# Last 256 output rows split into two single row blocks, the final column blocks multiplied the other way round, and x centred ahead of its matmuls

## The diff under test

The 256 last rows become two blocks of 128 rows (`single`), each with its own PSUM banks, loaded one after the other in loads of 24, 24, 16 and 18, 14, 10, 8, 6, 4, 2, 2 column blocks (one column block of one row block is 64 KB). Within a single block, even column blocks add up in the upper half of `acc1` and odd ones in the lower half; a matmul with two identities stacked (`fold`) turns the copy back and adds the halves. The last two loads of the second block (four column blocks) are multiplied with the adjacency stationary (128 x 128) and x_drop moving (64 columns), straight into `z1`. x_drop is centred on VectorE before the first matmul, where before the turning back multiplied with a centring matrix. The square of a single block is summed by ScalarE itself (`accum_out`).

```diff
-NARROW_LOADS = [8, 8, 8, 8, 8, 8, 4, 4, 4, 2, 2]
+SINGLE_LOADS = [[24, 24, 16], [18, 14, 10, 8, 6, 4, 2, 2]]
+DIRECT = [0, 2]
...
+        def multiply_single(pe, i, slot, blocks, first, end):
+            for b in range(blocks):
+                h = b % 2
+                last = nc.tensor.matmul(acc1[i][h * D:(h + 1) * D, 0:P], xd[:, first + b, :],
+                                        adj_ring[:, slot, b * P:(b + 1) * P],
+                                        start=(first + b < 2), stop=(first + b >= end - 2))
+            last.then_inc(tile_used, 1)
+        def multiply_direct(pe, i, slot, blocks, first):
+            for b in range(blocks):
+                last = nc.tensor.matmul(z1[i][:, 0:D], adj_ring[:, slot, b * P:(b + 1) * P], xd[:, first + b, :],
+                                        start=False, stop=(first + b == ROWS - 1))
+            return last
+        def fold_back(pe, i):
+            pe.wait_ge(acc1_copied, i + 1)
+            return nc.tensor.matmul(z1[i][:, 0:D], aggT1[i][:, :], fold[:, :], start=False, stop=(DIRECT[i] == 0))
...
-            pe.wait_ge(xd_ready, XPARTS)
+            pe.wait_ge(xd_ready, 1)
...
-            turn_back(pe, LOOPED, WIDE)
-            for blocks in NARROW_LOADS:
...
-            turn_back(pe, LOOPED + 1, NARROW)
+            for i in range(2):
+                first = 0
+                moved = len(SINGLE_LOADS[i]) - DIRECT[i]
+                end = sum(SINGLE_LOADS[i][:moved])
+                for k, blocks in enumerate(SINGLE_LOADS[i][:moved]):
+                    pe.wait_ge(adj_loaded[n % SLOTS], (n // SLOTS + 1) * 16)
+                    multiply_single(pe, i, n % SLOTS, blocks, first, end)
+                    first += blocks
+                    n += 1
+                    if k == 0:
+                        if i == 0:
+                            turn_back(pe, LOOPED, WIDE)
+                        else:
+                            fold_back(pe, 0).then_inc(z1_ready, 1)
+            for k, blocks in enumerate(SINGLE_LOADS[1][moved:]):
+                if k == DIRECT[1] - 1:
+                    fold_back(pe, 1)
+                pe.wait_ge(adj_loaded[n % SLOTS], (n // SLOTS + 1) * 16)
+                last = multiply_direct(pe, 1, n % SLOTS, blocks, first)
+                first += blocks
+                n += 1
+            last.then_inc(z1_ready, 1)
...
+        def act_single(act, i, loads):
+            act.wait_ge(tile_used, loads)
+            nc.scalar.copy(aggT1[i][:, :], acc1[i][:, 0:P]).then_inc(acc1_copied, 1)
+            act.wait_ge(z1_ready, i + 1)
+            nc.scalar.activation(sq1[i][:, :], z1[i][:, 0:D], ACT.Square,
+                                 accum_out=sq_sum1[i][:, :]).then_inc(sq1_summed, 1)
...
+            dve.wait_ge(dropped, XPARTS)
+            nc.vector.tensor_reduce(xd_sum[:, :], xd[:, :, :], AX.X, ALU.add).then_inc(xd_summed, 1)
+            dve.wait_ge(xd_summed, 1)
+            nc.vector.scalar_tensor_tensor(xd[:, :, :], xd_sum[:, :].unsqueeze(2).to_broadcast([P, ROWS, D]),
+                                           -1.0 / D, xd[:, :, :], ALU.mult, ALU.add).then_inc(xd_ready, 1)
```

More of the change, by code:

```diff
@@ L33 @@
 ROUNDS = LOOPED * TILES // SLOTS
-NARROW = P
-WIDE = HALF - NARROW
-NARROW_LOADS = [8, 8, 8, 8, 8, 8, 4, 4, 4, 2, 2]
+WIDE = 3 * P
+WIDE_CB = 2 * WIDE // P
+WIDE_ROW0 = LOOPED * CB
+SINGLE_ROW = [WIDE_ROW0 + WIDE_CB, WIDE_ROW0 + WIDE_CB + 1]
+SINGLE_LOADS = [[24, 24, 16], [18, 14, 10, 8, 6, 4, 2, 2]]
+DIRECT = [0, 2]
+LOADS = [LOOPED * TILES + TILES, LOOPED * TILES + TILES + len(SINGLE_LOADS[0])]
 XPARTS = 4
@@ L40, with build @@
 EPS = 1e-5
-def build(nc, x, adj_tiles, adj_wide, adj_narrow, u, out):
+def build(nc, x, adj_tiles, adj_wide, adj_single, u, out):
     f32 = mybir.dt.float32
@@ L59, in sem, with bank @@
             return ctx.enter_context(nc.semaphore(name))
+        def bank(name):
+            return ctx.enter_context(nc.psum_tensor(name, [P, HALF], f32))
         adj_ring = sb("adj_ring", [P, SLOTS, TB * CHUNK])
@@ L66, in build @@
         ident = sb("ident", [P, P])
-        centre = sb("centre", [P, P])
+        fold = sb("fold", [P, D])
         eps = sb("eps", [P, 1])
         x_sum = sb("x_sum", [P, ROWS])
+        xd_sum = sb("xd_sum", [P, ROWS])
         aggT = sb("aggT", [P, HALF])
@@ L75, in build @@
         y = sb("y", [P, CB, D])
-        acc = ctx.enter_context(nc.psum_tensor("acc", [P, HALF], f32))
-        z = ctx.enter_context(nc.psum_tensor("z", [P, CB, D], f32))
-        z_flat = z[:, :, :].rearrange("p b d -> p (b d)")
+        aggT1 = [sb(f"aggT1_{i}", [P, P]) for i in range(2)]
+        sq1 = [sb(f"sq1_{i}", [P, D]) for i in range(2)]
+        sq_sum1 = [sb(f"sq_sum1_{i}", [P, 1]) for i in range(2)]
+        std1 = [sb(f"std1_{i}", [P, 1]) for i in range(2)]
+        rstd1 = [sb(f"rstd1_{i}", [P, 1]) for i in range(2)]
+        y1 = [sb(f"y1_{i}", [P, D]) for i in range(2)]
+        acc = bank("acc")
+        z = bank("z")
+        acc1 = [bank(f"acc1_{i}") for i in range(2)]
+        z1 = [bank(f"z1_{i}") for i in range(2)]
         x_loaded = [sem(f"x_loaded{i}") for i in range(XPARTS)]
@@ L83, in build @@
         mask_ready = sem("mask_ready")
+        dropped = sem("dropped")
+        xd_summed = sem("xd_summed")
         xd_ready = sem("xd_ready")
@@ L86, in build @@
         ident_zero = sem("ident_zero")
-        blocks_set = sem("blocks_set")
         eps_ready = sem("eps_ready")
         ident_ready = sem("ident_ready")
-        centre_ready = sem("centre_ready")
+        fold_ready = sem("fold_ready")
         acc_copied = sem("acc_copied")
@@ L97, in build @@
         z_begin = sem("z_begin")
+        acc1_copied = sem("acc1_copied")
+        z1_ready = sem("z1_ready")
+        sq1_summed = sem("sq1_summed")
+        std1_ready = sem("std1_ready")
+        rstd1_ready = sem("rstd1_ready")
+        y1_ready = sem("y1_ready")
         out_stored = sem("out_stored")
+        last_stored = sem("last_stored")
         block = ctx.enter_context(nc.Block())
@@ L119, in _ @@
                 n += 1
-            first = 0
-            for blocks in NARROW_LOADS:
[L122 to L128, removed]
+            at = 0
+            for i in range(2):
+                for blocks in SINGLE_LOADS[i]:
+                    sp.wait_ge(tile_used, n - SLOTS + 1)
+                    size = blocks * P
+                    sp.dma_start(adj_ring[:, n % SLOTS, 0:size],
+                                 adj_single[at:at + P * size].rearrange("(p c) -> p c", p=P)
+                                 ).then_inc(adj_loaded[n % SLOTS], 16)
+                    at += P * size
+                    n += 1
         @block.gpsimd
@@ L149, in start_z @@
             pe.wait_ge(z_begin, section + 1)
-            nc.tensor.matmul(z_flat[:, 0:2 * width // P * D], ident[:, :],
-                             xc_flat[:, bass.ds(row0 * D, 2 * width // P * D)], start=True, stop=False)
+            nc.tensor.matmul(z[:, 0:width], ident[:, :], xc_flat[:, bass.ds(row0 * D, width)],
+                             start=True, stop=False)
         def turn_back(pe, section, width):
@@ L156, in turn_back @@
             for k in range(width // P):
-                last = nc.tensor.matmul(z_flat[:, k * P:(k + 1) * P], aggT[:, k * P:(k + 1) * P], centre[:, :],
+                last = nc.tensor.matmul(z[:, k * P:(k + 1) * P], aggT[:, k * P:(k + 1) * P], ident[:, :],
                                         start=False, stop=(k == width // P - 1))
             last.then_inc(z_ready, 1)
+        def multiply_single(pe, i, slot, blocks, first, end):
[13 more added lines that the diff above has]
+            return nc.tensor.matmul(z1[i][:, 0:D], aggT1[i][:, :], fold[:, :], start=False, stop=(DIRECT[i] == 0))
         @block.tensor
@@ L163, in _ @@
             pe.wait_ge(ident_ready, 1)
-            pe.wait_ge(centre_ready, 1)
-            pe.wait_ge(xd_ready, XPARTS)
+            pe.wait_ge(fold_ready, 1)
+            pe.wait_ge(xd_ready, 1)
             with pe.Fori(0, LOOPED) as g:
@@ L175, in _ @@
                 pe.wait_ge(adj_loaded[n % SLOTS], (n // SLOTS + 1) * 16)
-                if t == TILES - 1:
-                    start_z(pe, LOOPED, LOOPED * CB, WIDE)
+                if t == TILES - 2:
+                    start_z(pe, LOOPED, WIDE_ROW0, WIDE)
+                    for i in range(2):
+                        nc.tensor.matmul(z1[i][:, 0:D], ident[:, :], xc[:, SINGLE_ROW[i], :], start=True, stop=False)
                 multiply(pe, n % SLOTS, TB, t * TB, WIDE)
                 n += 1
-            turn_back(pe, LOOPED, WIDE)
[L181 to L184, removed]
+            for i in range(2):
+                first = 0
[14 more added lines that the diff above has]
+                    fold_back(pe, 1)
                 pe.wait_ge(adj_loaded[n % SLOTS], (n // SLOTS + 1) * 16)
-                multiply(pe, n % SLOTS, blocks, first, NARROW)
+                last = multiply_direct(pe, 1, n % SLOTS, blocks, first)
```

(53 more changed lines are left out.)

## The computation

```python
# x: (8192, 64) f32, adj: (8192, 8192) f32, u: (8192, 64) f32
keep   = (u >= 0.1).astype(x.dtype)
x_drop = x * keep / 0.9
z      = x + jnp.matmul(adj, x_drop)
m = jnp.mean(z, axis=-1, keepdims=True)
v = jnp.var(z, axis=-1, keepdims=True)
return (z - m) / jnp.sqrt(v + 1e-5)
```

## The kernel as it stood

| what | value |
|---|---|
| time, median of 3 runs | 655.07 us (655.01 to 655.12) |
| span of the profiled execution (its own time is not given apart from the three) | 653.2 us |
| TensorE matmul busy | 487.2 us, 75% of the span |
| share of the chain that ended last: DMA / PE | 86% / 11% |
| DMA over the span | 421 GB/s; 427 to 431 in most slices |
| DMA from 630 to 635, 635 to 640, 640 to 645 us | 421, 414, 405 GB/s |
| reduction of x over 64 (L246), centring of x (L250) on VectorE | 4.41 us, 4.42 us |
| last copy, square, sum, square root, reciprocal, product begin at | 648.92, 649.76, 650.07, 650.39, 650.72, 650.92 us |
| last store issued at | 651.24 us |

### One profiled run, no edit

How to read it: one execution, slowest core, us unless ns; L and a number is a source line. 1 busy time by engine, 2 the same in 40 slices (tenths; PEclk the granted TensorE clock), 3 DMA queues, 4 the chain that set the end, 5 groups by cost and what they waited for, 6 DMA issues and landing times.

```text
span 653.2 us, 5501 instructions
## 1 busy us (share of the span) xinstructions
PE 487.2 (75%) x2386; PEld 161.2 (25%) x2386; DVE 30.2 (5%) x43; ACT 30.5 (5%) x41; POOL 0.7 (0%) x6
## 2 busy tenths in 40 slices
PE   0867777776787777777787677877778777787786
PEld 0212222222221222222232222222123122232255
DVE  5500000000000000000000000000000000000000
ACT  0000001000020001000010000100001000010000
POOL 0000000000000000000000000000000000000000
PEclk9999999999999999999999999999999999999999
DMA  8999999999999999999999999999999999999995
GB/s 339 429 427 426 430 425 430 428 428 429 427 428 428 428 428 428 430 426 429 428 427 430 427 429 427 429 430 427 429 428 427 431 427 428 425 428 425 426 420 227
DMA packets 22471, 274.84 MB, mean 421 GB/s; under 512 B 2496, under 2 KB 2752, under 8 KB 5312
## 3 DMA queue, kind: packets, MB, share of 16 engines
q1 hardware_dynamic: 21168, 272.64, 98.4%
q10 hardware_dynamic: 1296, 2.10, 0.8%
HBM read 272.63 MB, written 2.10 MB: 421 GB/s over the span
## 4 chain that ended last, share of the span: by engine, by line
DMA 86%; PE 11%; SPq 1%; issue 1%; ACT 0%; DVE 0%; ACTq 0%
DMA adj_ring<-adj_tiles 77%; PE acc L142 9%; DMA adj_ring<-adj_wide 8%; DMA adj_ring<-adj_narrow 2%; PE z L150 1%; SPq L109 1%; SPq L106 0%; SPq L107 0%; PE z L157 0%; SPq L114 0%; ACT aggT L195 0%; ACT std L199 0%; DVE sq_sum L219 0%; DVE y L223 0%; ACT sq L197 0%
## 5 line engine op out<-in xcount | busy, mean ns | idle before, releaser
L142 PE MATMUL acc<-adj_ring,xd 128*64 128x512 f32 (+2 forms) x2304 | 469.7, 553 | 145.6 <-DMA adj_ring<-adj_tiles 133.8
L142 PEld LDWEIGHTS acc<-adj_ring,xd 128*64 128x64 f32 x2304 | 150.7, 137 | 457.4 <-issue 219.8
L219 DVE TENSOR_REDUCE sq_sum<-sq 128x8 f32<-128x512 f32 (+2 forms) x9 | 5.6, 627 | 605.4 <-ACT sq L197 605.4
L195 ACT COPY aggT<-acc 128x512 f32<-128x512 f32 (+2 forms) x9 | 4.8, 539 | 541.5 <-PE acc L142 541.5
L150 PE MATMUL z<-xc,ident 128*128 (+2 forms) x18 | 9.2, 595 | 11.1 <-DMA adj_ring<-adj_tiles 10.2
L157 PE MATMUL z<-centre,aggT 128*128 128x128 f32 x64 | 9.5, 289 | 5.8 <-ACT aggT L195 5.8
L195 ACT ACT_TABLE_LOAD x7 | 9.0, 1283 | 67.2 <-DMA out<-y 66.2
L157 PEld LDWEIGHTS z<-centre,aggT 128*128 128x128 f32 x64 | 7.8, 191 | 12.9 <-ACT aggT L195 12.9
L199 ACT ACT_TABLE_LOAD x7 | 9.0, 1283 | 0.1
L150 PEld LDWEIGHTS z<-xc,ident 128*128 128x128 f32 x18 | 2.7, 188 | 18.0 <-issue 16.5
L223 DVE TENSOR_TENSOR y<-z,rstd 128x512 f32<-128x512 f32 (+2 forms) x9 | 5.7, 632 | 0.3
(11 more groups left out here) (5 smaller groups left out, 0.5 us busy)
## 6 DMA issues: line engine op xcount, KB each, us to landing
adj_ring<-adj_tiles SPq DMA_DIRECT2D x112, 2048.0 KB, 35.3
adj_ring<-adj_wide SPq DMA_DIRECT2D x16, 1536.0 KB, 26.8
adj_ring<-adj_narrow SPq DMA_DIRECT2D x6, 1024.0 KB, 22.4
xd<-u SPq DMA_DIRECT2D x4, 512.0 KB, 7.2
xc<-x SPq DMA_DIRECT2D x4, 512.0 KB, 7.9
out<-y ACTq DMA_DIRECT2D x7, 256.0 KB, 9.4
adj_ring<-adj_narrow SPq DMA_DIRECT2D x3, 512.0 KB, 14.2
adj_ring<-adj_narrow SPq DMA_DIRECT2D x2, 256.0 KB, 10.4
```

The lines of the kernel that those rows point to most:

```text
L142: last = nc.tensor.matmul(acc[h * D:(h + 1) * D, 0:width], xd[:, first + b, :], adj_ring[:, slot, col:col + width], start=(first + b == 0) ...
L195: nc.scalar.copy(aggT[:, 0:width], acc[:, 0:width]).then_inc(acc_copied, 1)
L219: nc.vector.tensor_reduce(sq_sum[:, 0:cb], sq[:, 0:cb], AX.X, ALU.add).then_inc(sq_summed, 1)
```

## Timing with the edit

| | time, median (lowest to highest) | runs |
|---|---|---|
| before | 655.07 us (654.77 to 655.24) | 15 |
| after | 653.75 us (653.56 to 654.00) | 15 |

A forecast was written before the change was run, and what follows sets the result against it. Adjacency transfers were taken to bound the kernel. Nothing at the start, 0.75 to 1.2 us at TensorE's end, about 0.45 behind it and perhaps 0.2 from transfers gave 1.2 to 1.9, likeliest 1.5: 653.5 us, range 652.3 to 654.7.

The forecast's parts named there:

- the two likelier cases of the forecast: Whole kernel: faster by over 0.2%, chance 0.55, and within 0.2% of before, chance 0.37.
- What bounds the kernel: Nearly everywhere: waits for the adjacency, transfers 86% of the chain; only work after the last landing or starved transfers matter.
- The forecast of no cost: Start: matmuls begin at about 25.3 us instead of 19.37, but queued loads (16.8 MB) keep transfers busy past 50 us; nothing counted.
- TensorE's end: End of the kernel: TensorE finishes at 648.5 to 649.0 us against 649.74 us, a gain of 0.75 to 1.2 us.
- The step that failed: End of the chain: copy and turning back of the last piece (0.28 and 0.50 us before) leave the chain.
- The five late matmuls: TensorE's end: five matmuls with a 128-column stationary come late, 0.31 us each, 1.55 us together.
- Behind TensorE: Steps after TensorE's last product: folding the sum into the square and halving operand widths save about 0.45 us.
- the step of the sum: Behind TensorE: the sum is folded into the square, saving 0.32 us with its gap.
- the half width: Behind TensorE: halved operand widths save about 0.15 us.
- Faster transfers in the last loads, 0.2 us: Last loads: fewer, longer rows in most of them may bring 0.2 us more, where the rate fell to 414 and 405 GB/s.

## Looking back

### Why the prediction was right, and where its sum was put together wrongly

The time came out at 653.75 us, where 653.5 us with a range of 652.3 to 654.7 was forecast; the gain, 0.2%, lies on the bound between the two likelier cases of the forecast, faster and unchanged. The main cause of the 1.32 us is that TensorE is done 1.06 us earlier, and the largest part of that is one matmul that the prediction did not name: the one that opens the output bank with centred x. It stood behind the last wait of TensorE, and the change moved it nearly 24 us ahead. Moved alone in the kernel before, it brought 0.56 us (655.04 to 654.48 us); put back late in the changed kernel, it cost 0.52 us (653.75 to 654.27 us).

- *What bounds the kernel.* Nearly everything waits for the adjacency, so only the start and the end were said to matter. That held: with x_drop centred first and nothing else changed, TensorE began at 25.57 us instead of 19.37 us and the kernel took 655.00 us against 655.04 us. The forecast of no cost, argued from the eight loads in the queue, was right: after the change the transfers ran at 423 to 433 GB/s from 20 to 60 us, as before.
- *TensorE's end.* Its last product was forecast for 648.5 to 649.0 us and ended at 648.68 us, against 649.74 us before, a gain of 1.06 us. The size was right and its parts were not, so it is partly luck that it came out. The prediction read the 2.56 us of matmuls after the last wait as one block of multiplication, and gave no terms that lead from its late matmuls to this end. The traces give them. The opening brought 0.57 us. The smaller loads brought 0.27 us (0.39 us in time), measured in the kernel before with the opening already moved. A shorter gap ahead of the copy and a shorter turning back of a single block brought 0.11 us. Another 0.13 us is a landing that came earlier in the profile with the opening moved, not by that edit. The adjacency-stationary form took 0.02 us back.
- *The step that failed.* It is the sentence that the change takes the copy and the turning back of the last piece out of the chain, as a source of gain: it does take out the copy and half of the turning back, and puts as much in their place. Without the matmuls that have the adjacency stationary the kernel took 653.72 us, the same as with them. Four column blocks take 1.05 us in that form and 0.47 us in the ordinary one, and the 0.58 us between them is what hiding the copy and part of the fold saves (0.57 us). The five late matmuls were priced at 0.31 us each, 1.55 us together; they took 1.27 us (0.59, 0.22 and 0.46). The gain that this step was to bring came from the opening, which was no term of the sum.
- *Behind TensorE.* About 0.45 us was forecast and 0.29 us came (1.50 to 1.21 us from the last product to the store). The term was mis-sized in the summed square: the step of the sum was said to vanish with 0.32 us, but the square that sums takes 0.32 us where the plain one at half width takes 0.23 us. With the sum put back on VectorE the kernel took 653.92 us, so the summed square is worth 0.17 us; the half width is worth 0.12 us in the trace (0.15 forecast).
- *Faster transfers in the last loads, 0.2 us.* No trace shows them: the three windows of 5 us from 630 us on moved 417, 415 and 402 GB/s against 421, 414 and 405 before. The last load landed at 647.3 us against 647.5 us, and in both kernels TensorE came to it later than that (648.00 and 648.15 us), so this did not set the end.

### What to carry to other kernels

When a kernel that waits for transfers has a compute tail, read the tail instruction by instruction, and first look for one whose operands have long been there: here, moving it into an earlier wait of TensorE cost nothing that the time shows, and brought more (0.56 us) than the rewritten tail (0.34 us). A trick that takes a copy off the path has to be priced against what it puts on the path. Loads that shrink towards the end pay as long as the consumer still waits for them. Once it finds each one landed, as TensorE did here for its last 5.6 to 9.0 us, every instruction in its stream counts in full.

### What the runs showed of the hardware that was not expected

A matmul of another form in the middle of a stream cost more than itself, both times that it was tried. The opening stood in the chain with 0.42 us but cost 0.57 us, since the 32 records around it took 2.14 us in two parts and 1.99 us in one. Put back into the changed kernel, it stood with 0.37 us and cost 0.52 us, since the 84 records around it took 5.35 us in two parts and 5.20 us in one.

With f32 operands, a block with 128 stationary columns and 64 moving ones takes 0.26 us (1.05 us for four), one with 64 stationary and 128 moving ones 0.12 us (5.20 us for 42), the latter alternating between the halves of the array. Each matmul is two records here, and the weight loads took 192 ns and 137 ns per record in these two forms. The Trainium skill, "TensorE: Matmul & The Clock Gate", section "LDWEIGHTS (loading the stationary operand)", has the load's time grow in proportion to its columns; the trace agrees only in that more columns take longer: twice the columns took 1.4 times as long.

Halving the width shortened the sum on VectorE from 0.28 to 0.22 us in the timelines, and the final product, which is also another instruction there, hardly at all (0.29 to 0.28 us). The Trainium skill, "VectorE: DVE Perf Modes", section "The TRN2 errata — SBUF-src ops pay a fixed extra latency per instruction", says that steps which read from SBUF, as the sum does, pay a fixed cost per instruction that does not grow with the operand. The trace agrees: half the width saved 0.06 of the sum's 0.28 us, which leaves, as an estimate from the two records, 0.16 us that no narrower block would save.

The last loads landed later than most of their bytes were moved. In after, the last four loads (14 column blocks, 917,504 bytes) landed between 646.1 and 647.3 us, issue plus time to landing. Its windows of 1 us (columns: length, busy of PE, PEld, DVE, ACT, POOL, PEclk, DMA share, GB/s):

```profile
644.00:645.00 1.00, 1.00 (x20) 0.93 (x18) 0.00 (x0) 0.00 (x0) 0.00 (x0) 1.00 1.03 378
645.00:646.00 1.00, 1.00 (x20) 0.85 (x16) 0.00 (x0) 0.00 (x0) 0.00 (x0) 1.00 0.74 249
646.00:647.00 1.00, 1.00 (x22) 0.90 (x18) 0.00 (x0) 0.00 (x0) 0.00 (x0) 1.00 0.30 90
```

After 645 us only some 0.34 MB were still moved, less than half of those four loads, so most of their bytes were moved before 645 us and at least 1.1 us ahead of the landings. The DMA share, a mean over 16 engines, falls to 0.74 and 0.30; it would fit that some engines had finished while others had not, and that a load waits for the last of them, but no run isolated this.
